# A new order of the steps in an eight-core, two-layer transformer kernel: values of layer 1's cross attention and its joined weights made at other places

**Profile.** One profiled execution on the slowest core, in us unless ns is written; L12 is line 12 of the kernel. 1 busy time (PEld: TensorE's weight loads), 2 busy tenths in 40 slices (PEclk: granted clock), 3 DMA queues, 4 the chain that ended last, 5 costly groups with the idle time before them and its releaser, 6 DMA issues.

```text
span 98.3 us, 2053 instructions; the slowest of 8 cores (96.9 to 98.3 us)
## 1 busy us (share of the span) xinstructions
PE 86.8 (88%) x753; PEld 68.2 (69%) x753; DVE 51.1 (52%) x152; ACT 53.0 (54%) x134; POOL 14.0 (14%) x32
## 2 busy tenths in 40 slices
PE   4997698999998989989999999999999994489590
PEld 3865474775856868847889977767768884279390
DVE  5582639924513738107730842966685024992341
ACT  4103573187583060876888433699799610849040
POOL 4220042000041405400400400000000001150200
DMA  1749899989920000000000000000000000000000
GB/s 48 56 34 235 218 332 330 332 322 348 350 94 0 0 3 7 3 0 0 0 7 0 0 0 0 0 0 0 7 0 0 0 7 0 0 0 0 0 0 27
DMA packets 5896, 6.78 MB, mean 69 GB/s; under 512 B 4640, under 2 KB 5248, under 8 KB 5504
## 3 DMA queue, kind: packets, MB, share of 16 engines
q1 hardware_dynamic: 3824, 6.60, 22.7%
q10 hardware_dynamic: 2064, 0.07, 1.2%
HBM read 6.60 MB, written 0.07 MB: 68 GB/s over the span
## 4 chain that ended last, share of the span: by engine, by line
PE 65%; DVE 9%; issue 7%; DMA 7%; ACT 5%; POOL 2%; SPq 1%; POOLq 1%; ACTq 0%
DMA wv<-wa_in 7%; PE bank L408 5%; PE bank L418 5%; PE bank L611 4%; PE bank L634 4%; PE bank L430 4%; PE bank L480 4%; PE bank L594 4%; PE bank L397 3%; PE bank L622 3%; PE bank L602 3%; PE bank L567 3%; ACT probs L706 2%; PE bank L666 2%; PE bank L556 2%
## 5 line engine op out<-in xcount | busy, mean ns | idle before, releaser
L866 DVE TENSOR_REDUCE mx<-bank 128x2 fp32r<-128x512 f32 x16 | 9.9, 684 | 7.5 <-PE bank L397 7.4
L970 POOL TENSOR_TENSOR rstd<-ve,minus_half 128x1 f32<-128x1 f32 x10 | 5.5, 556 | 46.6 <-DVE ve L840 46.5
L703 ACT ACTIVATE probs<-bank 128x512 f32<-128x512 f32 x16 | 8.4, 604 | 5.8 <-PE bank L418 5.8
L784 ACT ACTIVATE pr<-bank,mx 128x256 f32<-128x256 f32 x16 | 7.4, 482 | 2.8 <-DVE mx L934 2.8
L836 DVE BATCH_NORM_STATS2 stats<-bank 128x6 f32<-128x128 f32 x8 | 2.4, 295 | 12.5 <-PE bank L646 5.0
L551 PE MATMUL bank<-blank 128*128 128x256 f32 x36 | 7.0, 306 | 0.0
L934 DVE TENSOR_REDUCE mx<-bank 128x2 f32<-128x512 f32 x8 | 5.1, 685 | 1.9 <-PE bank L611 1.9
L678 ACT ACT_TABLE_LOAD x4 | 5.1, 1283 | 1.3 <-PEq L1056 1.3
L824 DVE RECIPROCAL rden<-bank 128x8 f32<-128x8 f32 (+1 forms) x6 | 1.3, 221 | 8.2 <-PE bank L454 8.1
L551 PEld LDWEIGHTS bank<-blank 128*128 128x128 f32 x36 | 5.4, 197 | 0.2
L408 PE MATMUL bank<-qd,km 32*128 32x256 f32 x64 | 4.6, 399 | 1.0 <-ACT km L700 0.7
(11 more groups left out here) (145 smaller groups left out, 189.7 us busy)
## 6 DMA issues: line engine op xcount, KB each, us to landing
wd<-wd_in SPq DMA_DIRECT2D x1, 1792.0 KB, 20.5
kv<-kv_in SPq DMA_DIRECT2D x1, 1536.0 KB, 12.8
wc<-wc_in SPq DMA_DIRECT2D x1, 1536.0 KB, 16.6
wb<-wb_in SPq DMA_DIRECT2D x1, 704.0 KB, 8.4
rows<-rows_in SPq DMA_DIRECT2D x1, 384.0 KB, 7.2
x<-x_in SPq DMA_DIRECT2D x1, 128.0 KB, 2.7
kv<-kv_in SPq DMA_DIRECT2D x1, 96.0 KB, 3.6
wqd<-wa_in ACTq DMA_DIRECT2D x1, 64.0 KB, 4.1
```

The lines of the kernel that those rows point to most:

```text
L703: act.activation(probs[:, slot_of[(*step, 0)], :], ps[:], ACT.Exp, scale=SCALE0).then_inc(done, 1)
L784: ins = act.activation(pr1[:, i % 3, 2 * n + g, :], ps[:, n * TOK:(n + 1) * TOK], ACT.Exp, bias=mx1[:, head:head + 1], accum_out=sum1[:, h ...
L866: dve.tensor_reduce(mx0[:, :, 4 * g + i], ps[:].rearrange("p (q k) -> p q k", q=QT), AX_X, ALU.max, negate=True).then_inc(done, 1)
L970: pool.tensor_tensor(rstd[:, i:i + 1], ve[:, i:i + 1], minus_half[:], ALU.pow).then_inc(rstd_set, 1)
```

**Old kernel.**

- time, median of 3: 99.8 us (99.52 to 100.0)
- the profiled execution: 100.12 us, span 98.3 us on its slowest core
- spans of the eight cores: 96.9 to 98.3 us
- mean granted TensorE clock: 1.000 of full (2.4 GHz), 0.999 on one core
- busy: TensorE 88%, VectorE 52%, ScalarE 54%, GpSimd 14%
- chain that ended last: TensorE 65%, VectorE 9%, DMA 7%, issue 7%, ScalarE 5%

**Task.**

```python
# layer 0 (heads of 8, biases, exact GELU)
h = _layernorm(x, ln1_g, ln1_b); x = x + _mha(h, h, sa_...)
h = _layernorm(x, ln2_g, ln2_b); x = x + _mha(h, context, ca_...)
h = _layernorm(x, ln3_g, ln3_b)
x = x + gelu(h @ mlp_w1.T + mlp_b1) @ mlp_w2.T + mlp_b2
# layer 1 (heads of 64, gated MLP)
x = _attn(_ln(x, g1, b1), _ln(x, g1, b1), Wq1, Wk1, Wv1, Wo1, bo1) + x
x = _attn(_ln(x, g2, b2), context, Wq2, Wk2, Wv2, Wo2, bo2) + x
x = _geglu_ff(_ln(x, g3, b3), Wp, bp, Wf, bf) + x
```

**Patch.** Only the list of steps is changed. `cv1` leaves its place between `b2` and `c2` of layer 0's cross attention (ca0) and stands in the LayerNorm of layer 0's MLP (ff0), where `vw` stood. `vw` moves to the LayerNorm of layer 1's cross attention (ca1), in place of four `hot`. The four `wt` are spread otherwise (one in ca0's LayerNorm, ahead of `q0c`; one ahead of `a2`; one ahead of `o0`; one in sa1's LayerNorm as before). `ck0` stands behind the last `o0` of self attention instead of ahead of the last two `pv0`. There are 3 `hot` fewer in all (181 steps instead of 184), the others stand partly at other places, and the order inside sa0, sa1 and ff1 differs in small ways.

```diff
--- before.py
+++ after.py
@@ -84,14 +84,14 @@
 
 
 ORDER = """
-sa0: ln pre: hot sa0: ln nm nm T T pre: hot bs sa0: k0 q0 pre: hot sa0: v0 km km km b0 c0 a0 a0 a0 v0 a0 b0 pv0 b0 c0
-a0 o0 a0 a0 a0 c0 a0 a0 a0 a0 b0 pv0 c0 a0 a0 a0 a0 pre: ck0 sa0: o0 pv0 pv0 o0 pre: hot sa0: o0 pre: hot ca0: ln sa0:
-oT oT wo0 wo0 ca0: ln nm pre: ck1 ca0: nm T up T q0c pre: hot ca0: up q0c b2 pre: cv1 ca0: c2 a2 a2 a2 a2 pvc0 pvc0
-pre: wt ca0: o0 o0 pre: wt ca0: oT ff0: ln ca0: oT ff0: ln ca0: wo0 wo0 ff0: nm nm pre: vw ff0: T T up pre: wt ff0: up
-w1 sa1: ln ff0: w1 w1 w1 w2 pre: hot sa1: ln pre: g1 sa1: nm nm T pre: wt sa1: T v1 q1 up k1 k1 b1 b1 q1 v1 k1 nr1 nr1
-v1 k1 t1 b1 pv1 b1 t1 v1 wo1 nr1 t1 nr1 pv1 t1 pv1 pv1 wo1 ca1: ln sa1: wo1 wo1 pre: hot hot ca1: nm pre: hot hot ca1:
-T up s1 s1 s1 nr s1 nr pT nr pre: hot hot ca1: pvc1 nr pT pT pT ff1: ln nm ca1: pvc1 pvc1 pvc1 pre: hot hot hot hot
-ff1: T pre: hot ff1: wg wg wg up wp wp wg wp wp w2
+sa0: ln ln nm pre: hot sa0: nm T T pre: hot bs sa0: k0 q0 km km km v0 b0 pre: hot sa0: c0 a0 v0 a0 a0 a0 b0 pv0 b0 c0
+a0 a0 a0 a0 o0 c0 a0 a0 a0 a0 b0 pv0 c0 a0 a0 o0 a0 a0 pv0 pv0 o0 o0 pre: ck0 sa0: oT ca0: ln ln sa0: oT ca0: nm sa0:
+wo0 wo0 pre: ck1 ca0: up nm up pre: wt ca0: T T q0c q0c b2 c2 pre: wt ca0: a2 a2 pre: hot ca0: a2 a2 pre: hot ca0:
+pvc0 pvc0 pre: wt ca0: o0 o0 ff0: ln ca0: oT oT ff0: ln ca0: wo0 ff0: nm nm ca0: wo0 ff0: up pre: cv1 ff0: T pre: hot
+ff0: T up w1 sa1: ln ff0: w1 w1 w1 w2 sa1: ln nm pre: g1 sa1: nm T pre: wt sa1: T v1 q1 k1 k1 b1 up b1 k1 v1 nr1 k1 q1
+v1 t1 nr1 b1 pv1 b1 nr1 t1 v1 pre: hot sa1: nr1 wo1 t1 pv1 t1 pv1 pv1 wo1 ca1: ln sa1: wo1 wo1 pre: vw ca1: nm T up s1
+s1 s1 pre: hot ca1: nr s1 pre: hot ca1: pT nr pre: hot hot ca1: nr nr pvc1 pT pT pT ff1: ln nm ca1: pvc1 pvc1 pvc1
+pre: hot hot ff1: up pre: hot hot ff1: T wg wg wp wg wg wp wp wp w2
 """
```

**Effect.** Faster: a run takes 0.54% less time than it did.

The changed kernel takes 99.28 us (median of 7, 99.13 to 99.35) against 99.8 us (median of 7) before: a ratio of 0.9946, 95% interval 0.9933 to 0.9958. That is 0.52 us less, where 1.05 us less was forecast.

A forecast was written before the change was run, and what follows sets the result against it. TensorE was taken to set the pace almost everywhere (busy 88% of the span, 65% of the chain that ended last). Sum: 99.8 - 1.0 (cv1's move) - 0.1 (ck0) = 98.7 us; forecast 98.75 us, range 97.9 to 99.7.

The forecast's parts named there:

- The main cause of the gain: Layer 0's cross attention: without cv1 (37.10 to about 39.03), the four a2 queue behind GpSimd's maxima instead of TensorE.
- Its size: Layer 0's cross attention: maxima end at 40.8, second pvc0 near 42.5 instead of 43.56; 1.0 to 1.1 us gained.
- One giveback: ScalarE, ahead of b2: the first wt's 0.60 us eviction falls between kb and qc, putting b2 0.5 us later.
- The other: Layer 0's self attention: ck0 moved behind the last pv0 gains 0.1 us.
- the way to a slower kernel: ScalarE: evictions of wt and ck0 push the chain 0.6 and 0.7 us, plus new bank waits; 100.4 us, slower 0.09.
- vw was free: Layer 1's cross attention: vw replaces four zero products, ending at 81.58 before the transpose's 81.84; at most 0.1 us lost.

**Why the forecast had the direction and twice the gain.**

The forecast was 98.75 us: about 1.0 to 1.1 us won where layer 1's cross-attention values (cv1) leave layer 0's cross attention, 0.1 us won by ck0's new place, the joined weights (vw) free. Measured: 99.28 us against 99.8.

**The main cause of the gain held.** The forecast was that TensorE, with cv1's 1.93 us gone from layer 0's cross attention, would wait for GpSimd's copies of the maxima, so that only a part of the 1.93 us comes back. Without cv1 the stretch from the scores b2 to the end of the last product with the values takes 6.34 us instead of 7.54. With only cv1 and vw moved in the kernel before, it was 6.34 or 6.35 us on every core with the full clock, so these 1.20 us come from cv1's move and from no other part of the new list. GpSimd's copies are what ends the wait then: in that kernel TensorE idled 0.54 us in front of a2, the subtraction of the maxima, until the first of them was there.

**Its size was wrong by 0.3 us.** The forecast let 1.7 us pass between the last of the maxima and the end of the last product; it is 2.04 us (40.76 to 42.80). It had taken 0.5 us each for the last a2 and its exponential. That is their pitch in a group of four, in which neighbours overlap: before, four exponentials took 2.06 us and four a2 2.00 us. At the end of a chain more has to pass: 0.71 us from the last maxima to the end of a2's products (40.76 to 41.47), 0.65 us to the end of the exponential (42.12; one alone takes 0.60 us) and 0.68 us to the end of the last product. The two zero products around a2 are not to blame: with cv1 and vw moved alone, and no zero product there, the tail was 2.05 us.

**One giveback was seen and well sized.** The first wt stands between the evictions of kb (keys of layer 1) and qc (queries) on ScalarE. The forecast put b2 0.5 us later for it; it was 0.49 us. With wt behind both query projections 0.45 us of it came back and the kernel took 98.84 us. The forecast left out TensorE's half of the same step, which starts the projection 0.43 us later as well. It did not show in the time, as ScalarE held qc longer; without the eviction some 0.2 us would have stayed (an estimate: the first projection ended at 35.63, and kb, which was the limit before, at 35.43).

**The other had the wrong sign.** ck0 behind the last product with the values was to gain 0.1 us on TensorE. On TensorE nothing was gained: the turn of the attention output started 6.30 us behind the last transposed scores, 6.31 before. But ck0's result is emptied by ScalarE in three operations, 0.65 us from 30.38 to 31.03, and the eviction of the turned output (onT), the next link of the chain, stands behind them in ScalarE's order. The output projection wo0 started 0.24 us later for it; with ck0 put back the stretch was 7.10 us again, 7.09 before, and the kernel took 99.01 us. The forecast named this eviction as part of the way to a slower kernel and left it out of its own sum.

**vw was free, as said.** It ends as the LayerNorm's transpose becomes ready: from layer 1's first values to its cross-attention scores it takes 26.11 us before and after. With the same step in the LayerNorm ahead of layer 1's self attention, where g1 already stands, the stretch there grew by 1.69 us. So the change can be told in one line: vw's time on TensorE went into an idle wait, cv1 took the place that this made, and of the 1.93 us that cv1 had held TensorE 1.20 arrived, since the maxima were next in line.

**Sum.** -1.20 (cv1 gone) + 0.49 (wt ahead of qc) + 0.24 (ck0 ahead of onT) = -0.47 us of stretches; the time fell by 0.52 us. In the same terms the forecast had about -1.56 (cv1) + 0.5 (wt) - 0.1 (ck0) + 0 (vw). So two steps missed, by about 0.35 us each: the end of the chain behind the maxima, and ck0's eviction, which was put at nothing. Both givebacks undone together gave 98.63 us, with 0.64 us less in the stretches. That this lies near the forecast's 98.75 us is chance: the forecast already had wt's 0.5 us in it.

**What the forecast did not see at all is what the filling around a2 is good for.** With cv1 and vw moved alone the gain of 1.2 us in the stretch shrank to 0.53 us in the time (99.27 us). On one to three cores in 9 of 10 executions TensorE's granted clock fell to 0.50, from 2.4 to 1.2 GHz (on the slowest core from 41 to 44 us), behind the stretch in which it had waited, at a price of 1.0 us on such a core (0.46 up to the end of the last product with the values, 0.55 behind it). With four zero products in that place in addition and nothing else changed the kernel took 98.56 us, and the clock was 1.000 on all cores in all four executions, though on another chip. The changed kernel has two zero products and a wt there, and its mean clock stayed at 0.998 or more; whether either of these alone would be enough for it was not tried. What decides which core falls was not found.

**What to carry to other kernels.**

When a step is moved in a list that all engines share, cost it on every engine that has a part in it. Here ScalarE's half of ck0 and of wt, 0.65 and 0.60 us long, came ahead of the eviction that the chain was waiting for, and wo0 started 0.24 us and b2 0.49 us later; with each step placed elsewhere, the same work cost 0.01 and 0.07 us against the kernel with cv1 and vw moved alone. Work out the end of a chain with the full length of each last operation and the step from engine to engine, not with the pitch of a group. And where work is taken out of the middle of a busy stretch of TensorE, look at the granted clock of every core behind it, not at the slowest one of a single run, before the gain is counted.

**What the runs showed of the hardware that was not expected.**

- TensorE had idled for 0.54 us in front of a2 and then gone at the pace of GpSimd's copies, before a fall of the granted clock from 1.00 to 0.50, that is 1.2 GHz. With the same instruction stream the clock fell on some cores and not on others, and on different cores from one execution to the next. The Trainium skill ("TensorE: Matmul & The Clock Gate", "Part 1: The HAM clock gate") says that a monitor of TensorE's activity switches its clock between half and full; the trace agrees, with 0.50 from 41 to 44 us and 1.00 from 45 us on.
- With four products of zeros that nobody reads in the wait, no core's mean clock was under 1.000 in four executions, where without them one to three of the eight cores had 0.982 or 0.983 in 9 of 10. The two were measured on different chips.
- Behind the last c0, the stretches between two named starts on one core repeat to 0.01 to 0.03 us over eight cores and several kernels, as long as the granted clock is full, while the spans of the cores scatter by up to 1.4 us. So differences of 0.2 us can be read there from a single profile.
